# A two-layer graph attention kernel: the order of the second layer's work in a step rearranged

## The chip, the cores and the metric

The kernel runs on one core of a Trainium2 chip. The metric is the device time of one execution in microseconds, the median of three runs. An execution is one program: five engines (TensorE for matmuls, VectorE, ScalarE, GpSimd, and SyncE, which issues the transfers) with an instruction stream each, tied together by semaphores.

## The reference, cut to what matters

Two attention layers over 128 graphs of 128 nodes with 512 features.

```python
# layer 0, 8 heads of 64
Q, K, V = x @ W_q + b_q, x @ W_k + b_k, x @ W_v + b_v       # split into heads
scores = einsum('bihd,bjhd->bhij', Q, K) / 8
scores += (x @ w_g[:D])[:, :, None] + (x @ w_g[D:])[:, None, :] + b_g + log(adj + 1e-9)
x1 = einsum('bhij,bjhd->bihd', softmax(scores), V) + x
# layer 1, one head of 512
s = (x1 @ Wq + bq) @ (x1 @ Wk + bk).T / sqrt(512)
s = where(adj == 0, -1e18, s)
attn = where(adj == 0, 0, softmax(s))
y = x1 + (attn @ x1) @ Wc
out = (y - mean) * rsqrt(var + 1e-5) * gamma + beta          # per row
```

## The kernel before

The 128 graphs go through in 32 groups of four (`GG = 4`, `NG = 32`), so the usual tile is 128 x 512 fp32. Step t works on two groups at once: layer 0 of group t, and layer 1 of group u = t - 1; near its end it projects q and k of group t + 1. Steps 1 to 30 are alike (`step`), the first and the last have functions of their own. Every large product is made of three matmuls over a high and a low part of each operand (`hi_lo_part`, L242), where the low part is the operand less its high part. For the input of group t + 1, ScalarE makes `x_hi` (`next_x_high`, L899) and GpSimd `x_lo` (`next_x_low`, L1514), in four chunks; `project_k(t + 1, 0)` waits for each chunk of `x_lo`.

Each engine runs its instructions in the order in which they are written, so the order of the calls in `step` and `layer1_begin` is the schedule.

- TensorE: `visit` (pv of group u: the attention of layer 0 by V, one pv for each of four head pairs; then the scores of group t), `project_v` 0 to 2, `g_whole` 0 to 3 (x1 by the product of Wq and Wk), `project_v(3)`, `pair_scores` (layer 1's scores), `y_whole` 0 to 3 (x1 @ Wc), then the projections of k and q of t + 1 with `context` (layer 1's attention by y) among them. The PSUM banks are shared: `g_whole(0)` and (1) take the banks of head pair 1's scores and wait for the two halves of its `maxima`; `project_v(3)` waits for the first half of pair 2's, `y_whole(0)` and (1) for the halves of pair 3's.
- VectorE: for each head pair c the `maxima` (bias added, row maximum), then, when ScalarE has done the exponentials (`exps`), the reciprocals of their sums (`recips`), and, when GpSimd has multiplied by them (`probabilities`), the transpose in blocks of 32 (`turn`). All pairs share one tile `probs`, so maxima of the next pair follow the turn. Between them stands the work of layer 1: the low part of x1 (`x1lo`), sixteen transposes that turn x1 into rows (`x1_rows`; it waits for the stores of the group before, s_out), `row_term` (a sum over each row), `masked_scores`, the transpose of the second attention (`turn_attention`), `factors1` (the reciprocal sums of layer 1), `next_gate` (the gate terms a and c of t + 1, from the rows of x in `xn`), `y_low`, `residual1` (with the row's mean and variance) and `bias` (a + c - log adj for t + 1).
- ScalarE: `exps`, copies out of PSUM (`v_out`, `g_out`, `k_out`, `q_out`, `y_out`), `exp1` (layer 1's exponentials, behind `masked_scores`), `x_hi`, `log_adj`, `norm`.
- GpSimd: `probabilities`, `next_x_low`, `sigma` (reciprocal deviation) and `affine` (gamma and beta), behind which the store of a group of rows goes.
- SyncE issues every transfer of a step in one order, and waits for each one's turn. `move_probs(t, c)` (L285) stores the turned tile to DRAM, waits for that, and loads it back in four pieces, which completes the transpose; `move_attention` does the same for layer 1; `load_x(t + 1, d)` brings the next input, `load_xn` its rows, `spread_c` stores the gate term c and loads it back to all partitions.

`penalties(u)` computes the mask term of layer 1 in two instructions from the adjacency tile into `att1`, at the end of the step before it is used; `load_adj(t + 1)` overwrites the adjacency tile behind it.

## Time and profile before

| | |
|---|---|
| median of 3 runs | 2356.94 us (2356.35 to 2359.34) |
| profiled execution, its own time | 2356.35 us |
| its span, first to last instruction | 2354.6 us |
| TensorE busy | 2259.9 us (96%), mean granted clock 0.989 |
| VectorE busy | 1856.3 us (79%) |
| ScalarE busy | 1240.2 us (53%) |
| GpSimd busy | 906.8 us (39%) |
| transfers | 277.82 MB, 118 GB/s in the mean |

An engine's busy time says how much of the span it had an instruction in work; on TensorE the instructions overlap, so its 96% does not mean that only 4% can be won. Which wait matters is read from the stretch in which TensorE stands still. The clock is the share of full speed that TensorE was granted; of its two levels, 1.2 and 2.4 GHz, the first is 0.5.

### The profile page before, as it was taken

To read this page: it belongs to the slowest core of one execution; us is meant where nothing else is said; L and a number is where in the kernel's file an instruction comes from. 1 tells how busy PE (TensorE), PEld (TensorE's weight loads), DVE (VectorE), ACT (ScalarE), POOL (GpSimd) and SP (SyncE) were. 2 spreads that over 40 slices of the span, in tenths; PEclk is the share of its full clock that TensorE was granted. 3 is DMA by queue.
4 is the path that set the end of the run, shared out by engine and by line. 5 is a ranking of instruction groups with operands and counts; after the bars stand their busy time and mean duration, and the time that the engine had idled before them with its cause. 6 is when DMAs were issued, how large, how long until landed. Compare 5 with 4: busy or idle time off the path is not lost.

```text
span 2354.6 us, 39731 instructions
## 1 busy us (share of the span) xinstructions
PE 2259.9 (96%) x13256; PEld 1872.5 (80%) x13256; DVE 1856.3 (79%) x5371; ACT 1240.2 (53%) x3492; POOL 906.8 (39%) x1139
## 2 busy tenths in 40 slices
PE   9999999999999999999999999999999999999998
PEld 6877788777887878877788877778777787777886
DVE  6687788777878787887788877877778778778886
ACT  6555555455554445555455545555455554555554
POOL 2144243443443433444424344334343343442443
PEclk9999999999999999999999999999999999999999
DMA  6333333333333343333333343333333333333332
GB/s 220 113 120 123 123 111 104 121 126 121 109 116 116 114 130 118 110 110 118 120 122 114 103 125 126 125 116 110 108 117 126 117 108 117 111 128 121 111 103 71
DMA packets 204061, 277.82 MB, mean 118 GB/s; under 512 B 26064, under 2 KB 128208, under 8 KB 203728
## 3 DMA queue, kind: packets, MB, share of 16 engines
q1 hardware_dynamic: 203568, 274.75, 36.5%
q8 instruction: 105, 1.72, 0.3%
q14 instruction: 100, 0.82, 0.1%
q10 hardware_dynamic: 288, 0.52, 0.1%
HBM read 166.34 MB, written 108.85 MB: 117 GB/s over the span
## 4 chain that ended last, share of the span: by engine, by line
PE 41%; DVE 24%; POOL 12%; issue 10%; DMA 8%; ACT 3%; SPq 2%; DVEq 0%
PE bank L244 11%; PE bank L245 11%; PE bank L246 11%; DVE x1n L1210 8%; POOL probs L1510 8%; DMA turn_dram<-turned 7%; DVE probs L1120 7%; PE bank L548 5%; POOL x_lo L1518 4%; DVE x_lo L1153 3%; ACT att L873 2%; SPq L275 2%; PE bank L535 2%; DVE att L1252 1%; DVE nmax L1120 1%
## 5 line engine op out<-in xcount | busy, mean ns | idle before, releaser
L1510 POOL TENSOR_TENSOR probs<-probs,rcp 128x512 f32<-128x512 f32 x256 | 275.8, 1098 | 792.2 <-DVE rcp L1130 792.0
L828 ACT ACTIVATE probs<-probs,nmax 128x128 f32<-128x128 f32 x1024 | 397.5, 392 | 36.0 <-DVE nmax L1120 36.0
L1210 DVE STREAM_TRANSPOSE x1n<-xT_land 32x512 f32<-32x512 f32 x496 | 348.5, 703 | 9.9
L244 PE MATMUL bank<-x_hi,wk_hi 128*128 128x512 f32 x512 | 215.3, 420 | 82.6 <-POOL x_lo L1518 82.4
L1139 DVE STREAM_TRANSPOSE turned<-probs 128x1024 f32<-128x1024 f32 x128 | 159.4, 1246 | 148.0 <-DMA turn_dram<-turned 85.4
L1518 POOL TENSOR_TENSOR x_lo<-xT_land,x_hi 128x512 fp32r<-128x512 f32 x124 | 165.4, 1356 | 241.0 <-ACT x_hi L778 241.0
L1120 DVE CUSTOM_DVE_ANT_0 probs<-bank,ln_adj 128x128 f32<-128x128 f32 x1024 | 227.1, 287 | 4.1
L244 PEld LDWEIGHTS bank<-x_hi,wk_hi 128*128 128x128 f32 x512 | 98.5, 192 | 137.8 <-POOL x_lo L1518 120.9
L246 PE MATMUL bank<-x_hi,wk_lo 128*128 128x512 f32 x512 | 206.4, 403 | 0.0
L245 PE MATMUL bank<-x_lo,wk_hi 128*128 128x512 f32 x512 | 206.1, 403 | 0.0
L244 PE MATMUL bank<-wc_hi,x_hi 128*128 128x512 f32 x512 | 203.2, 397 | 0.0
L244 PE MATMUL bank<-wv_hi,x_hi 128*128 128x512 f32 x512 | 203.1, 397 | 0.0
L244 PE MATMUL bank<-x_hi,wq_hi 128*128 128x512 f32 x512 | 201.8, 394 | 0.0
L245 PE MATMUL bank<-x_lo,wq_hi 128*128 128x512 f32 x512 | 200.9, 392 | 0.0
L246 PE MATMUL bank<-x_hi,wq_lo 128*128 128x512 f32 x512 | 200.2, 391 | 0.0
L246 PE MATMUL bank<-wv_hi,x_lo 128*128 128x512 f32 x512 | 199.5, 390 | 0.0
L244 PE MATMUL bank<-x_hi,wm_hi 128*128 128x512 f32 x512 | 199.5, 390 | 0.0
L245 PE MATMUL bank<-wc_lo,x_hi 128*128 128x512 f32 x512 | 199.4, 389 | 0.0
L246 PE MATMUL bank<-wc_hi,x_lo 128*128 128x512 f32 x512 | 199.4, 389 | 0.0
L245 PE MATMUL bank<-wv_lo,x_hi 128*128 128x512 f32 x512 | 199.3, 389 | 0.0
L246 PE MATMUL bank<-x_hi,wm_lo 128*128 128x512 f32 x512 | 199.2, 389 | 0.0
L245 PE MATMUL bank<-x_lo,wm_hi 128*128 128x512 f32 x512 | 199.2, 389 | 0.0
(154 smaller groups left out, 5199.9 us busy)
## 6 DMA issues: line engine op xcount, KB each, us to landing
turn_dram<-turned SPq DMA_DIRECT2D x128, 512.0 KB, 2.9
probsT<-turn_dram SPq DMA_DIRECT2D x512, 128.0 KB, 2.7
xT_land<-in_xT SPq DMA_DIRECT2D x126, 256.0 KB, 4.2
xn<-in_x SPq DMA_DIRECT2D x126, 256.0 KB, 3.9
out<-x1n SPq DMA_DIRECT2D x124, 256.0 KB, 2.0
adj_sb<-in_adj SPq DMA_DIRECT2D x32, 256.0 KB, 3.0
c_rows<-c_dram SPq DMA_DIRECT2D x31, 256.0 KB, 4.3
at_dram<-scratch SPq DMA_DIRECT2D x31, 256.0 KB, 2.3
```

The costliest lines, as they stand in the source:

```text
L244: nc.tensor.matmul(out_ap, st[0], mv[0], start=start, stop=False)
L245: nc.tensor.matmul(out_ap, st[0], mv[1], start=False, stop=False)
L246: return nc.tensor.matmul(out_ap, st[1], mv[0], start=False, stop=stop)
L275: sp.dma_start(xT_land[t % 2][:, d, :], xT[t * P:(t + 1) * P, d * COLS:(d + 1) * COLS])\
L548: mm = nc.tensor.matmul(b[e * HD:(e + 1) * HD, g * P:(g + 1) * P], v_sb[:, g, c * P + e * HD:c * P + (e + 1) * HD], probsT[c][:, :, e * GG ...
L828: op = nc.scalar.activation(probs[:, k, :], probs[:, k, :], ACT.Exp, bias=nmax[:, k:k + 1], scale=-1.0, accum_out=sums[:, k:k + 1])
L1120: op = nc.vector.tensor_tensor_reduce(out=probs[:, k, :], in0=s_banks(c)[h][:, (k % HALF) * P:(k % HALF + 1) * P], in1=ln_adj[:, k % HALF, ...
L1139: nc.vector.transpose(turned[:, :, :, :], probs[:, :, :].rearrange("p k (b r) -> p b k r", b=P // BLK))\
L1153: nc.vector.tensor_tensor(lo[:, c, :], x1_land(t)[:, c, :], hi[:, c, :].bitcast(f32), ALU.subtract).then_inc(s["dve_x1"], 1)
L1210: op = nc.vector.transpose(x1n[b * BLK:(b + 1) * BLK, :, :] .rearrange("p g (c a s) -> p a c g s", c=C, a=P // BLK)[:, a, :, :, :], x1_lan ...
L1510: nc.gpsimd.tensor_tensor(probs[:, half, :], probs[:, half, :], rcp[:, half].unsqueeze(2).to_broadcast([P, HALF, P]), ALU.mult)\
L1518: nc.gpsimd.tensor_tensor(x_lo[:, c, :], xT_land[(t + 1) % 2][:, c, :], x_hi[:, c, :].bitcast(f32), ALU.subtract).then_inc(s["pool_x"], 1)
```

## The change

It reorders calls within the steps of each engine and moves `penalties`.

- SyncE: `move_probs(t, 2)` goes ahead of the four `load_x`; `load_adj` goes behind them; `move_attention` goes ahead of `move_probs(t, 3)`, `load_xn(t + 1, 3)` behind it.
- TensorE: `project_k(t + 1, 2)` goes ahead of `context(u, 2)`.
- ScalarE: `exp1(u)` and `y_out(u, 0)` follow `exps(t, 3, 1)` directly; all four chunks of `next_x_high` follow them; `y_out(u, 1)` and `log_adj` come after.
- VectorE: the sixteen transposes are issued in four calls of four, all in the first two head pairs; the row terms go to pair 2, `masked_scores` to pair 3, ahead of `recips(t, 3)`; `turn(t, 3)` goes behind `factors1` and `turn_attention`; `bias(t + 1)` goes ahead of `residual1` 2 and 3. `penalties` is called by `masked_scores` and writes to `scratch`.
- GpSimd: `sigma` 2 and 3 go ahead of `affine` 1.

The diff, without the parts that only carry the same through first_step and the signatures:

```diff
@@ -386,9 +386,7 @@
 
             def step(t):
                 u = t - 1
-                sp.wait_ge(s["dve_mask"], nth("dve_mask", u))
-                load_adj(t + 1)
-                for c in range(2):
+                for c in range(C - 1):
                     move_probs(t, c)
                 for d in range(C):
                     sp.wait_ge(s["pe_sa"], nth("pe_sa", u, d))
@@ -396,11 +394,12 @@
                     if d == 0:
                         sp.wait_ge(s["dve_rows"], nth("dve_rows", u))
                     load_x(t + 1, d)
-                move_probs(t, 2)
+                sp.wait_ge(s["dve_mask"], nth("dve_mask", u))
+                load_adj(t + 1)
                 load_xn(t + 1, 2)
                 move_attention(u)
+                move_probs(t, 3)
                 load_xn(t + 1, 3)
-                move_probs(t, 3)
                 spread_c(t + 1)
                 if t + 2 < NG:
                     for g in range(2):
@@ -412,9 +411,10 @@
                 u = t - 1
                 sp.wait_ge(s["dve_a"], nth("dve_a", t, 3))
                 sp.dma_start(ident_last, ident_in).then_inc(s_ident, 16)
-                for c in range(C):
+                for c in range(C - 1):
                     move_probs(t, c)
                 move_attention(u)
+                move_probs(t, 3)
                 for g in range(GG):
                     store_rows(u, g)
                 for g in range(GG):
@@ -698,10 +698,10 @@
                 context(u, 1)
                 pe.wait_ge(s["dve_sa"], nth("dve_sa", u))
                 project_q(t + 1, 1)
+                pe.wait_ge(s["act_k"], nth("act_k", t + 1, 1))
+                project_k(t + 1, 2)
                 context(u, 2)
                 context(u, 3)
-                pe.wait_ge(s["act_k"], nth("act_k", t + 1, 1))
-                project_k(t + 1, 2)
                 late_projections(t + 1)
 
             def final_step(t):
@@ -896,11 +896,11 @@
                 act.wait_ge(s_rows_pe, g + 1)
                 nc.scalar.activation(rows_land(t)[:, g, :], rows_bank(g)[:, :], ACT.Copy).then_inc(s_rows_act, 1)
 
-            def next_x_high(t, d):
-                if d == 0:
-                    act.wait_ge(s["pe_v"], nth("pe_v", t, GG - 1))
-                act.wait_ge(s_x[d], 16 * (t + 2))
-                x_hi_chunk((t + 1) % 2, d)
+            def next_x_high(t):
+                act.wait_ge(s["pe_v"], nth("pe_v", t, GG - 1))
+                for d in range(C):
+                    act.wait_ge(s_x[d], 16 * (t + 2))
+                    x_hi_chunk((t + 1) % 2, d)
 
             def first_step():
                 wk_high(0)
@@ -977,18 +976,16 @@
                 v_out(t, 3)
                 exps(t, 3, 0)
                 exps(t, 3, 1)
+                exp1(u)
+                y_out(u, 0)
 
             def step(t):
 
                 u = t - 1
                 layer1_begin(t)
+                next_x_high(t)
+                y_out(u, 1)
                 log_adj(t + 1)
-                y_out(u, 0)
-                next_x_high(t, 0)
-                exp1(u)
-                for d in range(1, C):
-                    next_x_high(t, d)
-                y_out(u, 1)
                 att1T_high(u)
                 k_out(t + 1, 0)
                 q_out(t + 1, 0)
@@ -1009,8 +1006,6 @@
 
                 u = t - 1
                 layer1_begin(t)
-                y_out(u, 0)
-                exp1(u)
                 y_out(u, 1)
                 x1hi(t, 0)
                 x1hi(t, 1)
@@ -1198,21 +1193,20 @@
                 weigh(col_sum, [x1n[:, c, :] for c in range(C)], bq1_c, 1)
                 nc.vector.tensor_tensor(nmax1, bq1_c, bk1_c, ALU.mult).then_inc(s_sum, 1)
 
-            def x1_rows(u, first, last):
-
-                if first == 0:
+            def x1_rows(u, a):
+
+                if a == 0:
                     dve.wait_ge(s["dve_pv"], nth("dve_pv", u, C - 1))
                     if u > 0:
                         for g in range(GG):
                             dve.wait_ge(s_out[g], 16 * u)
-                for i in range(first, last):
-                    a, b = i // (P // BLK), i % (P // BLK)
+                for b in range(P // BLK):
                     op = nc.vector.transpose(
                         x1n[b * BLK:(b + 1) * BLK, :, :]
                         .rearrange("p g (c a s) -> p a c g s", c=C, a=P // BLK)[:, a, :, :, :],
                         x1_land(u)[a * BLK:(a + 1) * BLK, :, :]
                         .rearrange("p c (g b r) -> p b c g r", g=GG, b=P // BLK)[:, b, :, :, :])
-                if last == (P // BLK) ** 2:
+                if a == P // BLK - 1:
                     op.then_inc(s["dve_rows"], 1)
 
             def row_term(u, g):
@@ -1231,27 +1225,24 @@
                                                scale=1.0, scalar=r0_c, op0=ALU.mult, op1=ALU.add,
                                                accum_out=r_c[:, g:g + 1]).then_inc(s["dve_r"], 1)
 
-            def penalties(u):
-
-                if u == 0:
-                    dve.wait_ge(s_m, C + 2)
-                else:
-                    dve.wait_ge(s["dve_at"], nth("dve_at", u - 1))
-                nc.vector.tensor_scalar(flat(att1), flat(adj_sb[u % 2]), 0.0, 1.0, ALU.is_equal, ALU.subtract)\
+            def penalties(u, land):
+
+                nc.vector.tensor_scalar(land, flat(adj_sb[u % 2]), 0.0, 1.0, ALU.is_equal, ALU.subtract)\
                   .then_inc(s["dve_pen"], 1)
                 dve.wait_ge(s["dve_pen"], nth("dve_pen", u))
-                nc.vector.tensor_scalar(flat(att1), flat(att1), BIG, MASKED, ALU.mult, ALU.add)\
-                  .then_inc(s["dve_mask"], 1)
-
-            def masked_scores(u, stage=STEPS):
+                nc.vector.tensor_scalar(land, land, BIG, MASKED, ALU.mult, ALU.add).then_inc(s["dve_mask"], 1)
+
+            def masked_scores(u, land, stage=STEPS):
 
                 dve.wait_ge(s["dve_r"], nth("dve_r", u, 3))
+                if stage != LAST:
+                    penalties(u, land)
                 dve.wait_ge(s["dve_mask"], nth("dve_mask", u))
                 dve.wait_ge(s["pe_sa"], nth("pe_sa", u, C - 1))
                 for g in range(GG):
                     op = nc.vector.scalar_tensor_tensor(out=att1[:, g, :],
                                                         in0=sa_bank(stage)[:, g * P:(g + 1) * P],
-                                                        scalar=r_c[:, g:g + 1], in1=att1[:, g, :],
+                                                        scalar=r_c[:, g:g + 1], in1=land[:, g * P:(g + 1) * P],
                                                         op0=ALU.add, op1=ALU.max)
                 op.then_inc(s["dve_sa"], 1)
                 dve.wait_ge(s["dve_sa"], nth("dve_sa", u))
@@ -1405,36 +1395,34 @@
                 maxima(t, 0)
                 for c in range(C):
                     x1lo(u, c)
+                x1_rows(u, 0)
                 recips(t, 0)
-                x1_rows(u, 0, 2)
                 turn(t, 0)
                 maxima(t, 1)
-                x1_rows(u, 2, 6)
+                x1_rows(u, 1)
+                x1_rows(u, 2)
                 recips(t, 1)
-                x1_rows(u, 6, 8)
+                x1_rows(u, 3)
                 turn(t, 1)
                 maxima(t, 2)
-                x1_rows(u, 8, 12)
+                row_term(u, 0)
+                row_term(u, 1)
                 recips(t, 2)
-                x1_rows(u, 12, 14)
+                row_term(u, 2)
+                row_term(u, 3)
                 turn(t, 2)
                 maxima(t, 3)
-                x1_rows(u, 14, 16)
-                row_term(u, 0)
+                masked_scores(u, scratch[:, :])
                 recips(t, 3)
-                row_term(u, 1)
-                row_term(u, 2)
-                row_term(u, 3)
-                turn(t, 3)
-                masked_scores(u)
 
             def step(t):
 
                 u = t - 1
                 layer1_begin(t)
                 next_gate(t + 1, 0)
+                factors1(u)
                 turn_attention(u)
-                factors1(u)
+                turn(t, 3)
                 y_low(u, 0)
                 y_low(u, 1)
                 next_gate(t + 1, 1)
@@ -1445,24 +1433,24 @@
                 y_low(u, 3)
                 residual1(u, 0)
                 residual1(u, 1)
+                bias(t + 1)
                 residual1(u, 2)
                 residual1(u, 3)
-                bias(t + 1)
-                penalties(t)
 
             def final_step(t):
 
                 u = t - 1
                 layer1_begin(t)
+                factors1(u)
                 turn_attention(u)
-                factors1(u)
+                turn(t, 3)
                 y_low(u, 0)
                 residual0(t, 0)
                 residual0(t, 1)
                 y_low(u, 1)
                 x1lo(t, 0)
                 x1lo(t, 1)
-                penalties(t)
+                penalties(t, wg2_b[:, :])
                 residual0(t, 2)
                 x1lo(t, 2)
                 att1T_low(u)
@@ -1474,7 +1462,7 @@
                     residual1(u, g)
                 for g in range(GG):
                     row_term(t, g)
-                masked_scores(t, LAST)
+                masked_scores(t, wg2_b[:, :], LAST)
                 factors1(t)
                 residual_last(t, 0)
                 residual_last(t, 1)
@@ -1579,11 +1567,13 @@
                 for c in range(C):
                     probabilities(t, c)
                 next_x_low(t)
-                for h in range(2):
-                    for g in range(2 * h, 2 * h + 2):
-                        sigma(t - 1, g)
-                    for g in range(2 * h, 2 * h + 2):
-                        affine(t - 1, g)
+                for g in range(2):
+                    sigma(t - 1, g)
+                affine(t - 1, 0)
+                for g in range(2, GG):
+                    sigma(t - 1, g)
+                for g in range(1, GG):
+                    affine(t - 1, g)
             for c in range(C):
                 probabilities(NG - 1, c)
             normalise(NG - 2)
```

## Rows read from the trace of the kernel before

**Rows 1.** stretches of the execution: us, each engine's busy time, clock, DMA.

```profile
84.80:2262.40 2177.60, 2094.33 (x12362) 1744.81 (x12361) 1737.23 (x5016) 1148.53 (x3241) 858.28 (x1077) 0.99 0.37 117
...
1219.30:1226.00 6.70, 4.87 (x14) 3.11 (x14) 5.98 (x12) 2.84 (x9) 3.75 (x3) 0.75 0.35 112
```

**Rows 2.** TensorE's waits: us in all, times, longest.

```profile
PE bank L244 <- POOL x_lo L1518: 82.4, 72, 3.5
```

**Rows 3.** TensorE in one step: start, duration, what, idle before.

```profile
1175.56 3.71 PE L548 MATMUL bank<-probsT,v_sb 128*64 128x128 f32 x64
...
1191.28 0.39 PE L244 MATMUL bank<-x_hi,wm_hi 128*128 128x512 f32 x1
...
1208.37 0.48 PE L244 MATMUL bank<-wc_hi,x_hi 128*128 128x512 f32 x1
...
1222.02 0.52 PE L244 MATMUL bank<-x_hi,wk_hi 128*128 128x512 f32 x1 [1.83 <-POOL x_lo L1518]
...
1247.78 0.66 PE L548 MATMUL bank<-probsT,v_sb 128*64 128x128 f32 x8
```

**Rows 4.** ScalarE in the same step.

```profile
1181.54 0.40 ACT L828 ACTIVATE probs<-probs,nmax 128x128 f32<-128x128 f32 x1 [0.80 <-DVE nmax L1120]
...
1218.44 0.40 ACT L873 ACTIVATE att<-att,stats 128x128 f32<-128x128 f32 x1 [4.64 <-DVE stats L1258]
```

**Rows 5.** VectorE in the same step.

```profile
1180.57 0.29 DVE L1120 CUSTOM_DVE_ANT_0 probs<-bank,ln_adj 128x128 f32<-128x128 f32 x1
...
1182.27 2.49 DVE L1153 TENSOR_TENSOR x_lo<-xT_land,x_hi 128x512 fp32r<-128x512 f32 x4
...
1187.01 1.25 DVE L1139 STREAM_TRANSPOSE turned<-probs 128x1024 f32<-128x1024 f32 x1 [0.61 <-POOL probs L1510]
...
1190.11 2.85 DVE L1210 STREAM_TRANSPOSE x1n<-xT_land 32x512 f32<-32x512 f32 x4
...
1204.89 0.29 DVE L1120 CUSTOM_DVE_ANT_0 probs<-bank,ln_adj 128x128 f32<-128x128 f32 x1
...
1216.60 1.09 DVE L1252 SCALAR_TENSOR_TENSOR att<-bank,r_c,att 128x128 f32<-128x128 f32 x4
...
1234.23 0.74 DVE L1294 SCALAR_TENSOR_TENSOR x1n<-bank,stats,x1n 128x512 f32<-128x512 f32 x1
...
1240.62 4.01 DVE L1104 SCALAR_TENSOR_TENSOR ln_adj<-c_rows,a_c,ln_adj 128x128 f32<-128x128 f32 x4
```

**Rows 6.** GpSimd in the same step.

```profile
1178.61 1.28 POOL L1563 TENSOR_TENSOR x1n<-x1n,beta_b 128x512 f32<-128x512 f32 x1
...
1184.93 2.04 POOL L1510 TENSOR_TENSOR probs<-probs,rcp 128x512 f32<-128x512 f32 x2 [5.04 <-DVE rcp L1130]
...
1220.69 3.75 POOL L1518 TENSOR_TENSOR x_lo<-xT_land,x_hi 128x512 fp32r<-128x512 f32 x3 [6.52 <-ACT x_hi L778]
```

**Rows 7.** the row term's line: ns min/median/max.

```profile
L1230 DVE CUSTOM_DVE_ANT_0 scratch<-x1n,v_b,consts x124: 750/1293/1728, 120.1 to 2299.1; 128x512 f32<-128x512 f32 x124
```

**Rows 8.** SP's queue in the same step.

```profile
1196.57 0.34 SPq L294 DMA_DIRECT2D turn_dram<-turned  x1
...
1199.21 1.73 SPq L298 DMA_DIRECT2D probsT<-turn_dram  x4
...
1208.21 1.78 SPq L275 DMA_DIRECT2D xT_land<-in_xT  x4
```

**Rows 9.** load_x, window 1100 to 1300.

```profile
DMA to landing us min/median/max: 3.0/4.2/5.3
```

**Rows 10.** DMA issues: count, KB each, median us to landing.

```profile
xn<-in_x SPq DMA_DIRECT2D x126, 256.0 KB, 3.9
...
out<-x1n SPq DMA_DIRECT2D x124, 256.0 KB, 2.0
...
c_rows<-c_dram SPq DMA_DIRECT2D x31, 256.0 KB, 4.3
```

**Rows 11.** TensorE in the last step, its last pv.

```profile
2310.78 1.09 PE L548 MATMUL bank<-probsT,v_sb 128*64 128x128 f32 x16
```

More of the change, by code:

```diff
@@ L943, in first_step @@
                 v_out(0, 3)
-                for d in range(C):
-                    next_x_high(0, d)
+                next_x_high(0)
                 m_high(0)
@@ L1392, in first_step @@
                 bias(1)
-                penalties(0)
             def wc_low(d):
```

## The prediction

> **What bounds the kernel now.** I read the stretches first [rows 1]: the thirty middle steps take 2177.6 us, so 72.6 us each, and the last step the 92.2 that are left behind 2262.4. Then TensorE's waits [rows 2]: in the whole execution it waits for nothing of weight but one tile, x_lo, which GpSimd computes for the next step's first projection (82.4 us, 72 times). Then one step in order of time, all positions counted from its first pv at 1175.56 [rows 3]. g_whole(0) starts at 15.7, y_whole(0) at 32.8. The projections of the next step follow, do one chunk and wait 1.83 us; they go on at 46.5, and the next visit begins at 72.2. Around that wait the granted clock is 0.75 over 6.7 us [rows 1]: half speed for half of it, which costs 1.7. So TensorE needs 72.2 - 1.8 - 1.7 = 68.7 us for a step when nothing stops it, and 39.4 - 3.5 = 35.9 of them from y_whole(0) on; I use 35.75. Between y_whole(0) and the wait stand 51 matmuls in 11.85, so 0.23 each and 2.73 for a group of twelve; the four y are 11.0 of the 35.75. The waits are 82.4 / 30 = 2.75 a step [rows 2], and the other 1.15 up to 72.6 is the lower clock that follows some of them. The most that a change here can win is 3.9 x 30 = 117 us.
>
> The reader is to see why x_lo is late. ScalarE's exp1 starts at 42.9 [rows 4], when VectorE has done the masked scores (from 41.0 [rows 5]); three chunks of x_hi stand behind it in ScalarE's order and GpSimd's three x_lo (3.75 us [rows 6]) behind these: 45.1 to 48.9.
>
> Of the rest of the step I need VectorE's rhythm [rows 5]. The maxima of the four head pairs start at M0 = 5.0, then 12.7, 21.0 and M3 = 29.3. From a maxima M the first exponentials start at M + 0.97 [rows 4], the reciprocals are done and GpSimd starts at M + 4.4 and takes 2.05 [rows 6], the transpose `turn` 1.25, and the next maxima follow at M + 7.73 at the least. What VectorE does ahead of `recips` beyond the exponentials' end delays all of that; what it does between `recips` and `turn` is hidden for 2 us.
>
> **The change, part by part.** Each x1 transpose costs 0.71 us (four in 2.85 [rows 5]). They were cut to fit: 2 in the 2 us gap, 4 ahead of `recips`, and so on. Now they are laid out by quarters.
>
> Pair 0: the four low parts end at 9.1 [rows 5]; four transposes now stand ahead of `recips`, to 12.0. GpSimd 12.3 to 14.3, turn, M1 = 15.6 instead of 12.7: +2.9.
>
> Pair 1: maxima end at 17.4, eight transposes (5.7) instead of four stand ahead of `recips`: 23.15, reciprocals 23.4. Four more fill the gap to 26.3 (it has only 2.05: +0.8), turn, M2 = 27.6 instead of 21.0: another +3.7.
>
> Pair 2: two row terms, then the reciprocals at M2 + 4.4 = 32.0, then two row terms beside GpSimd. One takes 0.75 alone and 1.29 in the median, 1.73 at most [rows 7]; I take 2.9 for the two. turn from 34.9, M3 = 36.2 instead of 29.3: +6.9 in all.
>
> Behind M3: maxima to 37.95, penalties (two short instructions, 0.85 together; an estimate from the 128x512 forms, the same work that stood at the end of the step), masked scores 1.8 [rows 4, 5], so exp1 at 40.75 instead of 42.9. That is all that the reordering wins: 2.1 us.
>
> What waits for the later maxima? PSUM banks, so TensorE. g_whole(0) needs the first half of M1's maxima: 15.6 + 0.97 = 16.6, and TensorE is there at 15.7: 0.9 lost. project_v(3) needs M2 + 0.97 = 28.5; TensorE comes at 27.5 (four g of 2.73): 1.0 lost. y_whole(0) needs M3 + 0.97 = 37.15; TensorE comes at 32.8 + 1.9 = 34.7: 2.4 lost. Together 4.3 us where the old waits were 2.75. From y_whole(0) on, TensorE needs 11.0 for the four y and 24.75 to the next visit: 37.15 + 35.75 = **72.9 us** with no further wait and no loss of clock.
>
> SP's order: load_x stands behind move_probs(2) now. Its store goes at 36.2, the loads that wait for it 2.64 later [rows 8] and take 1.75, load_x is issued 40.6 to 42.4 instead of 32.7 to 34.4. The first chunk lands 4.2 later (3.0 to 5.3 [rows 9]): 44.85, behind exp1 and y_out(0) (42.95). x_hi 0.6, then four x_lo of 1.27 one after the other: 45.5 to 50.5. The fourth part of project_k(0) starts at 50.5 and 22.7 later the visit: **73.3 us** (72.1 with the landing of 3.0, but then the 72.9 above holds; 74.4 with 5.3). So the early exp1 buys nothing: x itself comes late. Queued behind load_x are load_adj, load_xn(2), move_attention, then move_probs(3): its store goes at 49.3 and its loads are out by 54, and only then load_xn(3), which stood ahead of it. That row lands between 2.6 (a store [rows 8]) and 3.9 [rows 10] later; I take 3.5, so 57.8. gate(3) is two instructions of the row term's form, 1.4 together, to 59.2; spread_c stores c behind it (2.6 again) and c_rows lands 4.3 after its issue, at 66.2 [rows 10].
>
> That is the next thing late. bias(t + 1) waits for it and stands now ahead of residual1(2) and (3). They used to be done at 65.1, where bias began; a residual1 is 1.6 (four from 1234.23 to 1240.62 [rows 5]). Bias beside one affine ends near 68.9, and the two residuals at 72. sigma(3), then three affines (1.28 an instruction [rows 6]) instead of two: the last of the six ends near 81, and its store lands 2.0 after its issue [rows 10], at 83.4. In the next step this is 83.4 - 73.3 = 10.1, and x1_rows(0) waits for these stores at 9.15: delay 0.9. Since GpSimd's affine now reaches 7.3 into the next step, where it ended at 4.3 [rows 6], it also meets the low parts of x1 (6.7 to 9.1), which read two SBUF tensors. The row term shows what such a meeting costs: +0.54 in the median, +1 at most, an instruction [rows 7]; four bias instructions beside affine took 4.0 [rows 5]. I take 0.6 once and no sum of the two, since they fill the same wait. The Trainium skill (SBUF — State Buffer, Who interferes with whom) holds that such an instruction and one of GpSimd that reads SBUF exclude each other for the whole instruction, so that issue order decides. By it the meeting costs at most the rest of one affine instruction, 0.6 here; if every x1lo met one it would be four times that, and the step would be near that of rival A.
>
> Clock: a stall of 2.4 us before y may bring the lower clock as those of today do in some steps. Where it falls, ten matmuls cost 0.2 more; it adds to 72.9, not to 73.3, and it shortens the delay of the stores. So a step is 73.3 + 0.9 = **74.2 us** with either. Thirty steps: 30 x (74.2 - 72.6) = +48.
>
> TensorE asks for project_k(2) ahead of context(2): no wait today between them, nothing gained; it covers the later gate(3), since context(2) is asked for at 63 and y_low(2) is done at 60. Without that cover it would cost 1.7. log_adj moves behind x_hi, so ScalarE's change of its table from Ln to Exp falls ahead of the next step's exps(0,0). Those exponentials would end at M0 + 4.4 = 9.4 and are asked for at 12.0; up to 2.6 us there are hidden by the four transposes.
>
> The last step: layer1_begin is 4.3 longer, and move_attention goes ahead of move_probs(3): at_dram at 44.7, its loads, the store, its loads landing near 55.4. pv(t,3) stood at 2310.78 - 2262.4 = 48.4 [rows 11]; everything of TensorE is behind it: **+7**. The first step: nothing on its path.
>
> Sum: 2354.6 + 48 + 7 = 2409.6 us of span; the profiled execution was 1.75 longer than its span (2356.35), and the median of the three runs 2356.94 is 0.6 above it. Forecast 2411.
>
> **Rivals.** (A) The wait for the stores feeds itself. The store's time counts from the same chain that it delays, so each us by which c_rows or an affine is later than I have it is a us per step. With 2 us more (x landing at 5.3 and gate 3 late): 75.8 a step, 2354.6 + 96 + 7 + 2 = 2460. For it: the long SP queue; against: GpSimd has slack in each step.
> (B) No delay of stores, x lands in 3.0, clock stays full: 72.9, so 2354.6 + 9 + 7 + 2 = 2373. For it: two of the three new waits are shorter than today's one of 1.83.
> (C) Faster. VectorE and GpSimd meet less than I add in pair 2: row terms 0.75 each. M3 = 35.3, TensorE's path 72.0, and with x landing before 3.9 a step of 72.1: 2354.6 - 15 + 7 + 2 = 2349. It decides from M3 below 35.5. Against it: the median of 1.29 [rows 7], with GpSimd in the same place.
> (D) The stall only changes its place: the three new waits equal the old, 2352 to 2361.
>
> **How the numbers follow.** My case 0.56, own range 2380 to 2435; A 0.14; B 0.12; C 0.11; D 0.07. Slower by over 0.2% (about what a measurement of this kernel can tell): 0.82. Faster: 0.11. Same: 0.07. The range 2350 to 2450 leaves out C and about half of A.
>
> **What would show it.** In the profile after, x_lo no longer leads TensorE's waits alone: waits for the maxima (named by nmax or probs) appear at g, v and y with 0.9, 1.0 and 2.4; M3 lies 36 us after the first pv; load_x is issued 8 us later; ScalarE waits for x's landing, 2 us a step; exp1 starts near 40.7; bias waits for c_rows; the last stores land some 9 to 10 us into the next step. I would be wrong if M3 lies under 35.5, if a step is under 72.6, or if the waits for the stores grow to several us.

## The result, and the profile after

The changed kernel takes 2444.78 us in the median of four runs (2437.28 to 2449.41), the kernel before 2356.64 beside it. The ratio is 1.037, 95% interval 1.0337 to 1.0404: 88 us slower. The page of its profiled execution (2449.76 us, span 2447.9), the span, TensorE's row, and the chain that ended last by engine and by line:

```profile
span 2447.9 us, 39731 instructions
...
PE 2291.7 (94%) x13256; PEld 1893.8 (77%) x13256; DVE 1859.7 (76%) x5371; ACT 1234.1 (50%) x3492; POOL 929.2 (38%) x1139
...
DVE 36%; DMA 25%; POOL 14%; issue 11%; PE 6%; SPq 5%; ACT 4%; DVEq 0%; ACTq 0%
DVE x1n L1204 13%; DMA at_dram<-scratch 6%; DMA c_rows<-c_dram 5%; POOL x1n L1551 5%; POOL x1n L1548 4%; DMA turn_dram<-turned 4%; DMA xn<-in_x 4%; DVE probs L1115 4%; ACT probs L828 4%; DVE turned L1134 3%; POOL probs L1498 3%; SPq L298 3%; DVE ln_adj L1099 3%; DMA out<-x1n 2%; DVE xn L1163 2%
```

TensorE has hardly more busy time than before, but it no longer leads the chain: VectorE, transfers and GpSimd do, with two transfers (at_dram, c_rows) near the top that the same list of before does not have. The chain of before, by engine:

```profile
PE 41%; DVE 24%; POOL 12%; issue 10%; DMA 8%; ACT 3%; SPq 2%; DVEq 0%
```

The two stretches that answer to [rows 1]:

```profile
84.08:2347.31 2263.23, 2123.68 (x12361) 1764.35 (x12360) 1739.31 (x5014) 1140.66 (x3239) 876.44 (x1073) 0.98 0.35 112
2347.31:2447.90 100.59, 86.62 (x537) 70.46 (x536) 69.80 (x187) 46.80 (x137) 38.07 (x51) 0.93 0.22 77
```

Thirty steps take 2263.2 us, 75.4 each instead of 72.6, which is 85.6 us of the difference; the last step takes 100.6 instead of 92.2, another 8.4. Some waits of the whole execution (us in all, times, longest), which answer to [rows 2]:

```profile
DVE scratch L1160 <- DMA xn<-in_x: 157.8, 32, 6.9
PE bank L244 <- DVE nmax L1115: 130.3, 61, 5.2
...
ACT x_hi L778 <- DMA xT_land<-in_xT: 91.6, 71, 3.3
...
DVE ln_adj L1099 <- DMA c_rows<-c_dram: 57.9, 31, 6.3
...
DVE x1n L1204 <- DMA out<-x1n: 19.1, 28, 1.8
...
PE bank L244 <- POOL x_lo L1506: 8.7, 24, 0.7
```

The wait for x_lo, 82.4 us before, is down to 8.7, but not because x_lo comes earlier: it is done 52.7 us after the first pv, where it was done at 49.4. TensorE itself comes later, since it has waited 130.3 us for the maxima (nmax), up to 5.2 at a time at `g_whole(0)`. ScalarE now waits for x itself to land. And VectorE waits for the rows of x (157.8), for c_rows (57.9) and for stores of the group before (19.1). All three lie on one way round, which the prediction priced at a delay of 0.9 us. The chain over one round of the steps (start, duration, what) shows how they hang together:

```profile
1185.87 5.94 DMA at_dram<-scratch
...
1193.67 2.66 DMA turn_dram<-turned
...
1198.12 2.88 DMA xn<-in_x
...
1202.43 1.44 DMA c_dram<-c_c
1203.88 4.29 DMA c_rows<-c_dram
...
1209.45 2.15 DVE ln_adj L1099 x3
...
1213.12 0.74 DVE x1n L1285
...
1216.11 1.24 POOL x1n L1548
...
1222.61 1.63 POOL x1n L1551
1224.26 2.02 DMA out<-x1n
1226.39 0.70 DVE x1n L1204
```

Read it as a ring. The turned attention is stored (5.9 us), move_probs(3) follows on SP's queue (2.7), then the rows of x for gate 3 (2.9), c's store (1.4) and its way back (4.3); bias waits, the two residuals stand behind bias, three affines behind these, the store behind the last, and the next step's x1_rows(0) behind the store. x1_rows(0) delays every maxima of that step and, with the last of them, the turned attention. The ring is as long as a step: it, and not TensorE, sets the 75.4.

SP's queue in that step, which begins at 1139.55, beside [rows 8]:

```profile
1177.59 0.34 SPq L294 DMA_DIRECT2D turn_dram<-turned  x1
...
1182.62 1.79 SPq L275 DMA_DIRECT2D xT_land<-in_xT  x4
...
1185.87 0.33 SPq L318 DMA_DIRECT2D at_dram<-scratch  x1
1191.83 1.75 SPq L321 DMA_DIRECT2D c_rows<-at_dram  x4
...
1198.12 0.43 SPq L283 DMA_DIRECT2D xn<-in_x  x1
...
1203.88 0.32 SPq L312 DMA_DIRECT2D c_rows<-c_dram  x1
```

load_x is issued 43.1 us after the first pv instead of 32.65, and the store of the attention needs 5.96 to the first of its loads. Transfers with their median time to landing, which answer to [rows 10]:

```profile
xT_land<-in_xT SPq DMA_DIRECT2D x126, 256.0 KB, 4.7
xn<-in_x SPq DMA_DIRECT2D x126, 256.0 KB, 5.0
...
at_dram<-scratch SPq DMA_DIRECT2D x31, 256.0 KB, 5.3
```

### The profile page after: what moved, and what is told of

It reads as the page before. It is cut to its first block, busy times and chain, and to the rows that moved or that the text cites. A ratio compares the mean times of both kernels' runs of the same rounds, so it can differ in the third digit from the quotient of the medians.

```text
span 2447.9 us, 39731 instructions
## 1 busy us (share of the span) xinstructions
PE 2291.7 (94%) x13256; PEld 1893.8 (77%) x13256; DVE 1859.7 (76%) x5371; ACT 1234.1 (50%) x3492; POOL 929.2 (38%) x1139
## 4 chain that ended last, share of the span: by engine, by line
DVE 36%; DMA 25%; POOL 14%; issue 11%; PE 6%; SPq 5%; ACT 4%; DVEq 0%; ACTq 0%
DVE x1n L1204 13%; DMA at_dram<-scratch 6%; DMA c_rows<-c_dram 5%; POOL x1n L1551 5%; POOL x1n L1548 4%; DMA turn_dram<-turned 4%; DMA xn<-in_x 4%; DVE probs L1115 4%; ACT probs L828 4%; DVE turned L1134 3%; POOL probs L1498 3%; SPq L298 3%; DVE ln_adj L1099 3%; DMA out<-x1n 2%; DVE xn L1163 2%
## 5 line engine op out<-in xcount | busy, mean ns | idle before, releaser
L1498 POOL TENSOR_TENSOR probs<-probs,rcp 128x512 f32<-128x512 f32 x256 | 303.2, 1205 | 900.1 <-DVE rcp L1125 900.1
L1204 DVE STREAM_TRANSPOSE x1n<-xT_land 32x512 f32<-32x512 f32 x496 | 348.6, 703 | 26.6 <-DMA out<-x1n 19.1
L244 PE MATMUL bank<-x_hi,wm_hi 128*128 128x512 f32 x512 | 222.3, 434 | 105.4 <-DVE nmax L1115 105.4
L1160 DVE CUSTOM_DVE_ANT_0 scratch<-xn,wg_b,consts 128x512 f32<-128x512 f32 x126 | 103.7, 823 | 178.9 <-DMA xn<-in_x 157.8
L842 ACT ACTIVATE x1n<-x1n,lnst 128x512 f32<-128x512 f32 x124 | 101.1, 816 | 241.7 <-POOL lnst L1540 241.7
L1537 POOL TENSOR_TENSOR lnst<-lnst,consts 128x1 f32<-128x1 f32 x124 | 24.0, 194 | 521.8 <-DVE lnst L1291 521.8
L245 PE MATMUL bank<-x_lo,wm_hi 128*128 128x512 f32 x512 | 217.8, 425 | 0.0
L244 PEld LDWEIGHTS bank<-x_hi,wm_hi 128*128 128x128 f32 x512 | 107.6, 210 | 141.0 <-issue 117.7
L246 PE MATMUL bank<-x_hi,wm_lo 128*128 128x512 f32 x512 | 216.1, 422 | 0.0
L244 PE MATMUL bank<-x_hi,wk_hi 128*128 128x512 f32 x512 | 204.6, 400 | 10.2 <-POOL x_lo L1506 8.7
L246 PE MATMUL bank<-x_hi,wk_lo 128*128 128x512 f32 x512 | 199.5, 390 | 0.0
```

What stands on the lines that cost most here:

```text
L244: nc.tensor.matmul(out_ap, st[0], mv[0], start=start, stop=False)
L245: nc.tensor.matmul(out_ap, st[0], mv[1], start=False, stop=False)
L246: return nc.tensor.matmul(out_ap, st[1], mv[0], start=False, stop=stop)
L842: nc.scalar.activation(rows[:, g, :], rows[:, g, :], ACT.Identity, bias=lnst[:, g, 3:4], scale=lnst[:, g, 2:3]).then_inc(s["act_nrm"], 1)
L1160: nc.vector.tensor_tensor_reduce(out=scratch[:, :], in0=rows, in1=wg1_b[:, :], scale=-1.0, scalar=nbg_c, op0=ALU.mult, op1=ALU.add, accum_ ...
L1204: op = nc.vector.transpose(x1n[b * BLK:(b + 1) * BLK, :, :] .rearrange("p g (c a s) -> p a c g s", c=C, a=P // BLK)[:, a, :, :, :], x1_lan ...
```

## The experiments

Each ran beside the kernel before on the same chip; a ratio is of that pair, with its 95% interval. The step is (start of the first pv of step 31 less that of step 1) / 30, from each profiled execution. In the table, positions in us after the first pv are means over steps 3 to 29, read from the timelines: the starts of the maxima M1 and M3, the start of exp1, the issue of the first load_x, the end of the last x_lo and the end of the last affine.

| kernel | us | ratio | step | M1 | M3 | exp1 | load_x | x_lo done | last affine ends |
|---|---|---|---|---|---|---|---|---|---|
| before | 2356.6 | 1 | 72.6 | 12.7 | 29.3 | 43.4 | 32.65 | 49.4 | 76.9 |
| changed | 2444.8 | 1.037 | 75.4 | 18.4 | 38.1 | 42.6 | 42.8 | 52.7 | 85.1 |
| changed, bias last | 2369.3 | 1.0040 (1.0023 to 1.0056) | 73.0 | 15.8 | 35.6 | 40.1 | 40.3 | 50.2 | 79.2 |
| changed, load_x early | 2395.8 | 1.0144 (1.0118 to 1.0171) | 73.6 | 17.1 | 36.9 | 41.4 | 34.4 | 49.6 | 81.9 |
| changed, both | 2344.6 | 0.9927 (0.9913 to 0.9942) | 72.0 | 15.6 | 35.4 | 39.9 | 32.55 | 48.05 | 76.9 |
| changed, GpSimd as before | 2410.5 | 1.0212 (1.0190 to 1.0234) | 74.2 | 17.2 | 37.0 | 41.5 | 41.65 | 51.4 | 82.5 |
| changed, transposes spread | 2331.5 | 0.9881 (0.9855 to 0.9906) | 71.7 | 12.9 | 29.5 | 40.5 | 34.2 | 48.7 | 77.9 |
| the same, x_hi first, bias last | 2293.4 | 0.9720 (0.9696 to 0.9744) | 70.2 | 13.8 | 30.4 | 41.8 | 35.1 | 45.5 | 78.6 |
| before, quarters | 2391.6 | 1.0126 (1.0108 to 1.0144) | 73.6 | 15.6 | 34.4 | 44.75 | 32.55 | 50.75 | 77.8 |
| before, bias early | 2361.3 | 1.0003 (0.9989 to 1.0016) | 72.6 | 12.7 | 29.3 | 43.4 | 32.65 | 49.4 | 78.15 |
| before, x_hi first | 2276.7 | 0.9642 (0.9619 to 0.9664) | 69.8 | 12.7 | 29.3 | 43.4 | 32.65 | 42.45 | 74.0 |
| the same, q(1) and k(2) early | 2280.3 | 0.9661 (0.9644 to 0.9678) | 70.1 | 12.7 | 29.3 | 43.5 | 32.65 | 42.5 | 75.4 |
| the same, ScalarE's order to match | 2232.2 | 0.9450 (0.9432 to 0.9467) | 68.4 | 13.0 | 29.55 | 43.7 | 32.9 | 42.6 | 75.4 |

**Bias behind the residuals again** (label a_bias_last).

```diff
-                bias(t + 1)
                 residual1(u, 2)
                 residual1(u, 3)
+                bias(t + 1)
```

> The changed kernel with bias(t + 1) put back behind residual1(3); nothing else. Loop theory (the step of 75.4 us is the round trip store, x1_rows, turn, move_attention, move_probs(3), load_xn(3), spread_c, bias, residual, affine, store): residual1(3) then ends near 68.5 instead of 75.6, the last affine near 79, x1lo is free of GpSimd (2.5 us instead of 4.5) and x1_rows waits for no store. M1 is back at 15.6, M3 at 36, and the step falls to 73.3 to 73.8, so 2380 to 2400. Layout theory (the transposes ahead of recips are the whole cost and the loop is only a witness): no change, 2435 to 2450.

2369.33 us (2367.39 to 2377.69). The ring is cut and 75 of the 88 us are back, 11 more than the loop theory's range allowed. TensorE's waits, and VectorE's for the stores:

```profile
PE bank L244 <- DVE nmax L1115: 89.0, 91, 2.0
...
PE bank L244 <- POOL x_lo L1506: 9.6, 30, 0.7
...
DVE x1n L1204 <- DMA out<-x1n: 2.8, 4, 1.1
```

The maxima lead TensorE's waits, with 89.0 us against 130.3, and x1lo, 4.5 us from first to last in the changed kernel, takes 2.6 here, since GpSimd's affine ends before it begins (79.2 - 72.9 = 6.3 against 6.7).

**load_x ahead of move_probs(2) again** (label a_loadx_early).

```diff
-                for c in range(C - 1):
+                for c in range(2):
                     move_probs(t, c)
                 for d in range(C):
                     ...
                     load_x(t + 1, d)
+                move_probs(t, 2)
```

> The changed kernel with the four load_x ahead of move_probs(2) again. If x's late landing and its bytes ahead of at_dram matter: x_lo is ready 5 us earlier, at_dram lands in 2.6 instead of 5.4 us, load_xn(3), bias and the last store come 3 us earlier, no store is waited for, and the step is set by the maxima alone: 72.9 plus some clock, 2365 to 2400. If the order of SP's queue is harmless: 2435 to 2450.

2395.84 us (2388.53 to 2401.8), at the upper end. The order of one queue is worth 49 us by itself, but the ring is not cut, as had been expected: the last affine ends at 81.9, which is 8.3 into the next step, and x1_rows still waits for stores.

```profile
DVE x1n L1205 <- DMA out<-x1n: 11.2, 22, 1.7
```

Both together:

> The changed kernel with both bias(t + 1) behind the residuals and load_x ahead of move_probs(2). If the late maxima alone set the remaining step (y_whole(0) behind M3 + 0.97, then 35.75 us of TensorE), it stays at the 72.9 of the kernel with bias put back: 2365 to 2372. If x's late landing is a second bound beside them, it falls by up to 0.4 a step and to 2355.

(label a_bias_loadx, both edits above.) 2344.58 us (2343.96 to 2345.24): below either forecast, and 0.7% faster than the kernel before. From the second on a step takes 71.9 us, one like the other (72.0 with the first), and TensorE waits there for nothing but maxima, 0.79, 0.76 and 1.17 a step. Some waits, and the store of the attention:

```profile
DVE scratch L1161 <- DMA xn<-in_x: 153.6, 32, 5.9
...
PE bank L244 <- DVE nmax L1116: 84.0, 92, 1.9
...
DVE ln_adj L1100 <- DMA c_rows<-c_dram: 6.8, 1, 6.8
```

```profile
at_dram<-scratch SPq DMA_DIRECT2D x31, 256.0 KB, 3.1
```

VectorE's wait for the rows of x is as long as in the changed kernel (157.8) and costs nothing here; it counted there only as a part of the ring. The waits for c_rows are gone but for one, and x1_rows no longer waits for stores.

So the four corners are 75.4 (both changed), 73.6 (load_x early), 73.0 (bias last) and 72.0 us a step (both). The late load_x costs 1.0 when bias is last, the early bias 1.6 when load_x is early, and the two together 3.4, which is more than the sum of 2.6: with bias last the late load_x makes x_lo late, with bias early it lengthens the ring.

**GpSimd's order put back** (label a_pool_old): affine 0 and 1 ahead of sigma 2.

```diff
-                for g in range(2):
-                    sigma(t - 1, g)
-                affine(t - 1, 0)
-                for g in range(2, GG):
-                    sigma(t - 1, g)
-                for g in range(1, GG):
-                    affine(t - 1, g)
+                for h in range(2):
+                    for g in range(2 * h, 2 * h + 2):
+                        sigma(t - 1, g)
+                    for g in range(2 * h, 2 * h + 2):
+                        affine(t - 1, g)
```

> The changed kernel with GpSimd's order put back: affine 0 and 1 stand ahead of sigma 2, so only two affines are left behind sigma(3) instead of three. The loop theory, cut at another place: the last affine ends one affine (2.6 us) earlier, residual1(3) + 1.2 + 5.2, the store is no longer waited for and x1lo runs free of GpSimd: 73.2 to 73.8 a step, 2375 to 2400, though bias stays early. If the loop is not what took the last 2.4 us a step: 2435 to 2450.

2410.48 us (2407.33 to 2411.45): neither. The ring is shorter (82.5 instead of 85.1 for the last affine), but half of what that gives goes to another wait:

```profile
PE bank L244 <- DVE nmax L1115: 94.6, 89, 2.1
PE bank L535 <- ACT q_sb L815: 32.7, 29, 2.9
```

The stores are hardly waited for any more (2.1 us in all). But sigma(2), and with it ScalarE's norm(2) and norm(3), now wait behind two affines and behind the late residuals. q_out(3) stands behind norm(3) in ScalarE's order, and the scores behind q_out(3): 1.1 us a step. Of the changed kernel's orders this one served the early bias.

**The transposes alone, on the kernel before** (label b_quarters).

```diff
+                x1_rows(u, 0, 4)
                 recips(t, 0)
-                x1_rows(u, 0, 2)
                 turn(t, 0)
                 maxima(t, 1)
-                x1_rows(u, 2, 6)
+                x1_rows(u, 4, 12)
                 recips(t, 1)
-                x1_rows(u, 6, 8)
+                x1_rows(u, 12, 16)
                 turn(t, 1)
                 maxima(t, 2)
-                x1_rows(u, 8, 12)
                 recips(t, 2)
-                x1_rows(u, 12, 14)
                 turn(t, 2)
                 maxima(t, 3)
-                x1_rows(u, 14, 16)
```

> The kernel before with only the sixteen transposes laid out as in the changed kernel (4 ahead of recips of pair 0, 8 and 4 in pair 1); row terms, masked scores, SP's and ScalarE's order stay. Layout theory: M1 15.6, M2 27.6, M3 35.2 instead of 29.3, so exp1 and the three x_hi behind it come 6 us later, x_lo is done near 55.5 and a step takes 78: 2500 to 2540. If what VectorE does ahead of recips were hidden: 2357.

2391.64 us (2390.07 to 2392.26). The first two maxima came where they were expected (15.6 and 27.6), M3 0.8 earlier (34.4), and the layout costs 31 us by itself, but 140 to 180 were expected. What failed is exp1: it starts at 44.75, only 1.4 later than before, not 6. Two transposes (1.4 us) no longer lie between M3 and it. And turn(3) in the kernel before waits for the store of turn(2), which SP issues behind load_x:

```profile
DVE turned L1139 <- DMA turn_dram<-turned: 85.4, 30, 4.0
```

That is 2.85 a step. Here this wait is gone (0.2 us in all): the store lands at 40.4, where it landed at 40.3 before, but turn(3) is not ready for it before 41.7. TensorE's waits are split between both kinds:

```profile
PE bank L244 <- DVE nmax L1120: 54.1, 91, 1.9
PE bank L244 <- POOL x_lo L1515: 48.4, 89, 1.3
```

**The transposes where they were, the rest as changed** (label a_spread): the counterpart. In `layer1_begin` the calls x1_rows(0, 2), (2, 6), (6, 8), (8, 12), (12, 14), (14, 16) and the row terms stand as before, masked_scores behind row_term(3), recips(3) ahead of row_term(1).

> The changed kernel with VectorE's transposes and row terms in the places that they had before (2, 4, 2, 4, 2, 2); masked scores stay ahead of turn(t, 3), and all orders of the other engines stay as changed. Layout theory: M3 is 29.3 again, TensorE waits for no maxima, exp1 starts near 39.4, x_hi runs behind it from 41.7, x_lo is done near 47.5, a step takes 70 to 71: 2280 to 2315, faster than the kernel before. If the changed SP order or the loop holds the step by itself: 2380 or more.

2331.51 us (2327.2 to 2336.48), 113 us below the changed kernel and 29 below the one before, though 16 above the range. M3 is back at 29.5, no maxima is waited for, and x_lo is done at 48.7 instead of the 47.5 expected, so a wait of 1.9 us a step is left for it:

```profile
PE bank L244 <- POOL x_lo L1509: 56.5, 116, 2.3
```

A step takes 71.7 us, not 70 to 71. The rest of the miss is the last step: the span has 100.3 us behind its first pv, against 92.2 before and 100.6 in the changed kernel. The chain of that step, which begins at 2234.41:

```profile
2277.44 2.01 DMA at_dram<-scratch
...
2281.30 2.77 DMA turn_dram<-turned
...
2288.43 1.98 PE bank L548 x16
```

The last pv waits for the loads of move_probs(3), whose store goes 46.9 us after the first pv; in the kernel before it goes at 38.7. On VectorE turn(3) now stands behind the turned attention, and on SP its store behind move_attention.

With x_hi ahead of exp1 and bias last:

```diff
                 exps(t, 3, 0)
                 exps(t, 3, 1)
+                if t < NG - 1:
+                    next_x_high(t)
                 exp1(u)
...
                 layer1_begin(t)
-                next_x_high(t)
                 y_out(u, 1)
...
-                bias(t + 1)
                 residual1(u, 2)
                 residual1(u, 3)
+                bias(t + 1)
```

> The kernel above with all x_hi ahead of exp1 and bias behind the residuals. The attention of layer 1 is turned earlier than in the kernel before with x_hi first (whose only wait left was 1 us a step for att1T_lo), so that wait should go: 68.8 to 69.3 a step, 2245 to 2270. If the other orders cost something of their own: 2277 or more.

(label spread_xhigh_bias.) 2293.42 us (2291.59 to 2294.47): the other orders do cost something. Against the kernel before with x_hi first (below) it is 8 us in the last step and 12 in the thirty others, and a wait that was expected to go did not:

```profile
PE bank L244 <- DVE att1T_lo L1264: 29.0, 24, 2.5
```

**An early bias on the kernel before** (label b_bias_early): bias(t + 1) ahead of residual1(2).

> The kernel before with bias(t + 1) ahead of residual1(2) and (3), as in the change; nothing else. Loop theory: c_rows lands about when bias is asked for and GpSimd's last affine has 5 us to spare until x1_rows, so nothing is given back: 2350 to 2365. If an early bias costs by itself 3 us a step, as the cut in the changed kernel alone would suggest: 2430.

2361.29 us (2355.93 to 2366.47), 1.0003 (0.9989 to 1.0016): nothing. The same edit is worth 75 us in the changed kernel. Here the last affine ends 1.3 later (78.15), and the stores behind it still land before x1_rows asks for them, at 7.9 against 9.4 in the mean; in the changed kernel they land at 11.8.

**x_hi ahead of exp1 on the kernel before** (label b_xhigh_first): what of the old wait was ScalarE's order.

```diff
-                next_x_high(t, 0)
-                exp1(u)
-                for d in range(1, C):
+                for d in range(C):
                     next_x_high(t, d)
+                exp1(u)
                 y_out(u, 1)
```

> The kernel before with exp1 behind all four chunks of x_hi instead of behind the first; nothing else. If the wait for x_lo is only this order: x_hi is done near 39, before exp1 can start (42.9), x_lo near 42, TensorE waits for nothing at 44, its clock stays full, and a step takes 68.7 to 70: 2240 to 2290. If the next limit (attention's way through DRAM, y_low, bias) is close behind: a step of 71 to 72, 2310 to 2345.

2276.70 us (2271.35 to 2282.43), 3.6% faster than the kernel before. x_lo is done at 42.45, ahead of TensorE; exp1 starts as before, because it waited for the masked scores anyway. What TensorE waits for now:

```profile
PE bank L244 <- DVE att1T_lo L1270: 29.9, 27, 2.8
```

Two more kernels follow that wait. First project_q(t + 1, 1) goes ahead of context(0), and project_k(t + 1, 2) between context(1) and context(2) (label b_xhigh_q1):

> The kernel before with all x_hi ahead of exp1 and, on TensorE, project_q(t + 1, 1) ahead of context(0) and project_k(t + 1, 2) between context(1) and context(2), so that 2.7 us of work stand in front of the wait for att1T_lo. If that wait (29.9 us in all) and what follows it are the rest above 68.7 a step: 2240 to 2262. If the later contexts make y_low, the residuals and the stores late: 2277 or more.

2280.29 us (2280.18 to 2284.47), ratio 0.9661 (0.9644 to 0.9678), no better than without: the wait went, and another of 1.32 us came in each step.

```profile
PE bank L244 <- ACT k_sb L810: 39.7, 30, 1.3
```

Then ScalarE's order to match (label b_xhigh_q1_k1):

```diff
                 q_out(t + 1, 0)
+                k_out(t + 1, 1)
+                q_out(t + 1, 1)
                 y_out(u, 2)
                 y_out(u, 3)
-                k_out(t + 1, 1)
-                q_out(t + 1, 1)
```

> The kernel above (x_hi ahead of exp1, project_q(t + 1, 1) ahead of context(0)) with ScalarE's k_out(t + 1, 1) and q_out(t + 1, 1) ahead of y_out(2) and y_out(3). The wait that took the place of the one for att1T_lo (1.32 us a step for k_sb) is ScalarE's order: k_out(1) stands behind y_out(2), which waits for context(0). If so it goes, and a step is 68.7 to 69.0: 2235 to 2252. If y_out behind q_out(1) makes context(2) wait instead: 2270 to 2285.

2232.23 us (2230.9 to 2232.45), ratio 0.945 (0.9432 to 0.9467), below the range. A step takes 68.4 us, clock 0.999, and TensorE waits for nothing in a middle step. The longest waits in the whole execution:

```profile
PE bank L612 <- DVE ln_adj L1054: 1.4, 1, 1.4
PE bank L535 <- DVE xT_land L1145: 1.2, 2, 1.0
```

This is about the 68.7 us that the prediction read from the trace of before as TensorE's need. The version beats both kernels.

## Why the prediction came out as it did

**What bounds a step.** TensorE's need of 68.7 us was right: the last kernel above takes 68.4 a step. That x_lo was late only because of exp1 in ScalarE's order was right too (x_hi ahead of exp1 gives 3.6%).

**VectorE's layout.** M1 at 15.6 and M2 at 27.6 are measured in the changed kernel with both edits undone. M3 was forecast at 36.2 and is 35.4 there; the row terms beside GpSimd were taken at 2.9 for two. Their line in the changed kernel (min, median, max in ns), against [rows 7]:

```profile
L1224 DVE CUSTOM_DVE_ANT_0 scratch<-x1n,v_b,consts x124: 745/776/1296, 114.9 to 2382.0; 128x512 f32<-128x512 f32 x124
```

The median is 776, not the 1293 that I took from the old place: two of the four run with GpSimd idle, and of the two beside it only the second meets it in full (0.81 and 1.29 in the step of 1139.55). With M3 so, y_whole(0) waits 1.17, not 2.4, and TensorE's path is 71.9 us, not 72.9. This is rival C's number, but as part of a slower kernel; it decides nothing while the ring is longer.

**x late through SP's order.** Forecast: 73.3 a step by x_lo, done at 50.5; measured with bias last: 73.0 and 50.2. That holds, and with the path by the maxima at 71.9 the late x costs 1.0 there, where the prediction had 0.4 between 72.9 and 73.3. In the changed kernel itself neither of the two paths sets the step.

**The delay of the stores.** This is the step that failed in its size. The prediction had it at 0.9 us of a step; cutting it gives 75.4 - 73.0 = 2.4. Its own numbers closed the ring, from x1_rows(0) at 9.15 to the landing at 83.4, in 74.25. Of these, 40.15 went to the store of move_probs(3) at 49.3 and 34.1 to the rest; measured are 42.0 and 33.5, in the mean of steps 3 to 29. The term that was mis-sized is the store of the attention. It was priced like a store on a free queue, 2.6; behind load_x's megabyte it lands in 5.3, and in 3.1 when load_x goes early and bias is last. The cheaper row terms gave 0.8 of this back.

The low parts of x1 do meet the late affines: I took 0.6 once, and they take 11.25 - 6.78 = 4.5 us instead of 2.5, so 2.0. Their line (ns min, median, max), 682, 686 and 693 before:

```profile
L1148 DVE TENSOR_TENSOR x_lo<-xT_land,x_hi x128: 675/836/1817, 92.3 to 2405.1; 128x512 fp32r<-128x512 f32 x128
```

The Trainium skill (SBUF — State Buffer, Who interferes with whom) says that an instruction of VectorE with two SBUF inputs and one of GpSimd that reads SBUF shut each other out for a whole instruction. The trace agrees: in the step of 1139.55 two of the four low parts start while an affine instruction runs, and both end 0.55 us after it, 1.79 and 1.78 long; with the affines out of the way x1lo is back at 2.6. But this meeting was rightly put into the same wait as the stores: x1lo ends at 11.25, the last store lands at 11.8, and x1_rows(0) starts at 11.9. The chain goes by affine and store, and the meeting lengthens it only by the last affine instruction, 1.63 instead of 1.28.

**The last step.** +7 forecast, +8.4 measured (100.6 against 92.2). Two smaller slips enter no sum: GpSimd's reach into the next step is 81 - 73.3 = 7.7, not 7.3, and the 0.2 that half speed costs is for each of the ten matmuls, which then start 0.43 apart and not 0.23.

**The forecast.** The sign holds, and 2445 lies in the range of 2350 to 2450, but near its end. It is outside my own case's 2380 to 2435, and nearer to rival A's 2460 than to that case's 2411; A named this very ring and had a chance of 0.14. That the range holds the result is in part luck: it was drawn to take in half of A, not from the case that the sum was built on. Of the +88 us, +54 were forecast. D is not the changed kernel, but with both edits undone the three waits for the maxima are 2.72 a step, as long as the old 2.75, and the step is 0.6 shorter than before. B's condition, no delay of the stores, is met in that kernel: 2344.6 against B's 2373, since M3 is earlier.

## What to carry to other kernels

Where a stall is taken from the engine that sets the pace, look for a ring: an output that a buffer of the next step waits for. Its length counts from its own start and not from a position in the step. Two delays in it can cost more than the sum of what each costs alone, and one edit can cost nothing in one kernel and 75 us in another. Before a late chain is made earlier, look at what stands ahead of it in its engine's order; here three copies moved ahead of exp1, on an engine that waited anyway, gave 3.6%, and two more such moves on TensorE and ScalarE brought it to 5.5%.

## What the runs showed of the hardware

The 256 KB store of the second attention landed in 5.3 us in the median in the changed kernel, where load_x's 1 MB, load_adj and load_xn were issued in the 3.3 us ahead of it (in the step of 1139.55), and in 2.3 in the kernel before:

```profile
at_dram<-scratch SPq DMA_DIRECT2D x31, 256.0 KB, 2.3
```

The granted clock fell to half speed in some of the steps after waits of 1.8 to 3.5 us in the kernel before (mean clock 0.989), and stayed at 0.998 in the kernel whose step has waits of 0.79, 0.76 and 1.17 us, though together they are as long as the old wait. No run varied the length of a wait alone, so more than that these two kernels differ so is not shown.
